# Prologue of a masked attention and graph kernel: copies by DMA, the diagonal by DMA, two PSUM buffers for mask tiles

**Profiler page.** One profiled execution on the slowest core, in us unless ns is written; L12 is line 12 of the kernel. 1 busy time (PEld: TensorE's weight loads), 2 busy tenths in 40 slices (PEclk: granted clock), 3 DMA queues, 4 the chain that ended last, 5 costly groups with the idle time before them and its releaser, 6 DMA issues.

```text
span 815.5 us, 22579 instructions
## 1 busy us (share of the span) xinstructions
PE 729.8 (89%) x9486; PEld 468.0 (57%) x9572; DVE 640.5 (79%) x1212; ACT 593.0 (73%) x558; POOL 460.0 (56%) x233
## 2 busy tenths in 40 slices
PE   2557789999999999999999999999999987788998
PEld 1333357565655666576556566755565655655456
DVE  7797888888789888988888788889888868665602
ACT  5876688888877888788788878888888989245110
POOL 1110566767666766686666767676767788534100
PEclk9879999999999999999999999999999989899999
DMA  9997889999989999999999999999999999890002
GB/s 277 386 421 280 254 174 188 212 188 216 205 188 193 217 205 195 202 205 208 209 190 208 205 197 199 203 207 190 244 209 209 217 216 194 178 187 21 1 27 78
DMA packets 335557, 163.10 MB, mean 200 GB/s; under 512 B 308960, under 2 KB 318048, under 8 KB 333408
## 3 DMA queue, kind: packets, MB, share of 16 engines
q1 hardware_dynamic: 335456, 161.65, 90.6%
HBM read 70.65 MB, written 14.16 MB: 104 GB/s over the span
## 4 chain that ended last, share of the span: by engine, by line
PE 59%; DVE 20%; issue 6%; DMA 5%; ACT 3%; POOL 3%; SPq 3%; DVEq 0%; ACTq 0%; POOLq 0%
DVE work L914 6%; PE aux_ps L1191 5%; PE aux_ps L1172 5%; PE aux_ps L1205 5%; DMA work<-work 4%; PE scores_ps L1278 4%; PE scores_ps L1279 4%; PE aux_ps L1209 4%; PE aux_ps L1347 3%; DVE aux_ps L897 3%; PE acc_ps L1247 3%; PE acc_ps L1245 3%; PE acc_ps L1246 3%; POOL work L586 3%; PE scores_ps L1280 3%
## 5 line engine op out<-in xcount | busy, mean ns | idle before, releaser
L586 POOL TENSOR_TENSOR work<-work 128x1024 f16<-128x1024 f32 x128 | 272.8, 2150 | 47.9 <-DMA work<-work 39.1
L615 POOL TENSOR_TENSOR work<-work 128x1024 f16<-128x1024 f32 x64 | 148.6, 2322 | 142.0 <-ACT work L733 141.9
L729 ACT ACTIVATE work<-scores_ps 128x1024 f32<-128x1024 f32 x128 | 130.3, 1018 | 98.1 <-PE scores_ps L1280 88.6
L897 DVE CUSTOM_DVE_ANT_0 aux_ps<-aux_ps,masks 128x1024 f32<-128x1024 f32 x120 | 146.7, 1233 | 44.8 <-PE aux_ps L1191 44.5
L914 DVE CUSTOM_DVE_ANT_0 work<-aux_ps,masks 128x1024 f32<-128x1024 f32 x128 | 155.9, 1218 | 19.6 <-POOL work L586 10.6
L733 ACT ACTIVATE work<-work 128x1024 f16<-128x1024 f32 x128 | 135.3, 1057 | 11.6
L657 ACT ACTIVATE work<-work,row_shift 128x2048 f32<-128x2048 f32 x64 | 127.1, 1987 | 0.0
L1301 PE MATMUL acc_ps<-values,work 128*128 128x65 f16 x1024 | 120.5, 193 | 5.2 <-DVE work L1087 3.6
L666 ACT ACTIVATE work<-work 128x2048 f16<-128x2048 f32 x64 | 121.2, 1894 | 0.0
L1305 PE MATMUL acc_ps<-values,work 128*128 128x65 f16 x1024 | 120.9, 196 | 0.0
L1303 PE MATMUL acc_ps<-values,work 128*128 128x64 f16 x1024 | 120.2, 193 | 0.0
(11 more groups left out here) (167 smaller groups left out, 1384.8 us busy)
## 6 DMA issues: line engine op xcount, KB each, us to landing
masks<-mask_rows SPq DMA_DIRECT2D x83, 512.0 KB, 4.4
work<-in_adj_dram SPq DMA_DIRECT2D x16, 1024.0 KB, 9.4
mask_rows<-packs SPq DMA_DIRECT2D x8, 512.0 KB, 6.8
mask_rows<-masks SPq DMA_DIRECT2D x8, 512.0 KB, 6.6
packs<-split_lo SPq DMA_DIRECT2D x28, 128.0 KB, 2.6
heads_kept<-head_out SPq DMA_DIRECT2D x28, 128.0 KB, 4.3
work<-work SPq DMA_TRANSPOSE x192, 4.4
work<-in_x_dram SPq DMA_DIRECT2D x4, 512.0 KB, 5.4
```

Source lines behind the costliest of these rows:

```text
L586: g_.tensor_tensor(row_lo_sb[:, cols], row_prob(r)[:, cols], row_hi_sb(r)[:, cols], ALU.subtract).then_inc(row_lo, 1)
L615: g_.tensor_tensor(prob_lo(n), prob(s), prob_hi(n), ALU.subtract).then_inc(lo_pool, 1)
L729: a.activation(prob(s), scores_flat, ACT.Exp).then_inc(exp_done, 1)
L897: v.tensor_tensor_reduce(out=aux_flat(n), in0=aux_flat(n), in1=rows[:, half * HALF:(half + 1) * HALF], scale=1.0, scalar=-3e38, op0=ALU.ad ...
```

**Starting point.**

| what | value |
|---|---|
| time, median of 3 | 821.56 us (820.24 to 821.58) |
| the profiled execution: its time, its span | 817.28 us, 815.5 us |
| PE busy | 729.8 us (89%) |
| DVE busy | 640.5 us (79%) |
| ACT busy | 593.0 us (73%) |
| POOL busy | 460.0 us (56%) |
| q1, the DMA queue: share of the 16 DMA engines | 90.6% |
| the last mask tile is in `mask_T`; first score matmul of head 0 | 72.2 us; 72.72 us |

**Task.**

```python
h = jnp.maximum(_layernorm(x, axis=-1), 0.0)          # x is 2048 x 256
adj1 = jnp.maximum(adj, eye)                          # adj is 2048 x 2048 of 0 and 1, fp32
q, k, v = h @ Wqs, h @ Wks, h @ Wvs                   # 8 heads, key width 64
scores = q @ k.T * 64 ** -0.5 + 0.01 * eye - 1e16 * (1.0 - adj1)
x = x + jnp.einsum('hqm,hmk,hko->qo', softmax(scores), v, Wo)
h = jnp.maximum(_layernorm(x, axis=-1), 0.0)
dis = (adj.sum(axis=1) + 1e-8) ** -0.5                # here adj has its own diagonal
x = x + ((dis[:, None] * adj * dis[None, :]) @ h) @ W.T + b
```

**Modification.** Four parts. The GpSimd copies of head 0's packed operands become DMAs, in SyncE's stream before the loads of adj's tiles 9 and 11 in order of loading, and the waits for them count 16 per DMA. The sum over each diagonal block goes, with its junk tile; `adj_diag` is read instead from adj in DRAM by one DMA of 2048 single elements, issued in head 4 at step 8. Its scaling changes to match. The transposed mask tiles alternate between `scores_ps` and `acc_ps`, so that a transpose waits for the copies of two tiles before.

```diff
+    adj_ends = bass.AP(tensor=adj.tensor, offset=0, ap=[[N + 1, P], [(N + 1) * P, NT], [1, 1]])
...
+        def mask_ps(c, half): return (scores_ps if c % 2 == 0 else acc_ps)[:, half, :].bitcast(bf16)
...
+            def pack_second(h, i):
...
+                sp.wait_ge(aux_done, job("proj", h, i) + 1)
...
+                if h >= 1:
+                    done = packs_dma
+                else:
+                    done = packs_half
+                sp.dma_start(qB(par)[0:64, cols], split_hi[0:64, :]).then_inc(done, 16)
+                sp.dma_start(kB(par)[0:64, cols], split_lo[64:128, :]).then_inc(done, 16)
+                if h == 0:
+                    return
...
             for j in range(NT):
+                if j in (9, 11):
+                    pack_second(0, (j - 9) // 2)
                 if j >= NA:
                     sp.wait_ge(mask_raw, j - NA + 1)
                 sp.dma_start(rows_in(j), adj_rows[TILES[j]]).then_inc(rows_loaded[j % NA], 16)
...
+                    if h == 4 and s == 8:
+                        sp.dma_start(adj_diag.rearrange("p (t o) -> p t o", o=1), adj_ends,
+                                     allow_slow_non_contiguous=True).then_inc(diag_loaded, 16)
...
-            def pack_second(i):
-
-                cols = slice(i * HALF, (i + 1) * HALF)
-                pool.wait_ge(aux_done, job("proj", 0, i) + 1)
-                g_.tensor_copy(qB(0)[0:64, cols], split_hi[0:64, :]).then_inc(packs_half, 1)
-                g_.tensor_copy(kB(0)[0:64, cols], split_lo[64:128, :]).then_inc(packs_half, 1)
...
                         if h == 0:
-                            dve.wait_ge(packs_half, 2 * i)
+                            dve.wait_ge(packs_half, 32 * i)
...
                 dve.wait_ge(mask_raw, j + 1)
-                if j >= 1:
-                    dve.wait_ge(mask_built, j)
-                link(v.tensor_tensor_reduce(out=diag_junk[:, :], in0=blk,
-                                            in1=id32[:, :], scale=1.0, scalar=0.0, op0=ALU.mult, op1=ALU.add,
-                                            accum_out=adj_diag[:, t:t + 1]))
-                settle()
...
                 if s == 7:
-                    link(v.tensor_scalar(adj_diag[:, :], adj_diag[:, :], 1.0 / BIG, None, ALU.mult))
+                    dve.wait_ge(diag_loaded, 16)
+                    link(v.tensor_scalar(adj_diag[:, :], adj_diag[:, :], 1.0, -1.0, ALU.mult, ALU.add))
...
                 pe.wait_ge(mask_built, AT[NR + c] + 1)
-                if c >= 1:
-                    pe.wait_ge(maskT_act if half == 0 else maskT_dve, c)
+                if c >= 2:
+                    pe.wait_ge(maskT_act if half == 0 else maskT_dve, c - 1)
                 for u in range(MP):
                     k = half * HALF + u * P
-                    last = m.transpose(scores_ps[:, half, :].bitcast(bf16)[:, u * P:(u + 1) * P],
+                    last = m.transpose(mask_ps(c, half)[:, u * P:(u + 1) * P],
                                        mask_buf(NR + c)[:, k:k + P], idb[:, :])
```

More of the change, by code:

```diff
@@ L184, in adj_preln_kernel @@
         head_out = sb("head_out", [P, NT, KD], fp32)
-        diag_junk = sb("diag_junk", [P, P], bf16)
         id32 = sb("id32", [P, P], fp32)
@@ L345, in adj_preln_kernel @@
         late_loaded = sem("late_loaded")
+        diag_loaded = sem("diag_loaded")
         x_parts = [sem(f"x_parts{i}") for i in range(4)]
@@ L426, in _ @@
                              Wvs[:, t * P:(t + 1) * P, :].rearrange("h p k -> p h k")).then_inc(w_loaded, 16)
+            def pack_second(h, i):
+                par, cols = h % 2, slice(i * HALF, (i + 1) * HALF)
+                sp.wait_ge(aux_done, job("proj", h, i) + 1)
+                if i == 0 and h == 1:
+                    masks_stored(sp)
+                    sp.wait_ge(maskT_filled, 2 * NCT)
+                if i == 0 and h > 1:
+                    sp.wait_ge(scores_ready, (h - 1) * ST)
+                if h >= 1:
[6 more added lines that the diff above has]
+                    return
+                sp.dma_start(qA(par)[64:128, cols], split_lo[0:64, :]).then_inc(packs_dma, 16)
             def store_mask(m):
@@ L473, in store_head @@
                     .then_inc(head_stored[b], 16)
[L475 to L486, removed]
             def heads_back(dst, part, n):
@@ L587, in row_low @@
                                      ALU.subtract).then_inc(row_lo, 1)
-            def pack_second(i):
-                cols = slice(i * HALF, (i + 1) * HALF)
-                pool.wait_ge(aux_done, job("proj", 0, i) + 1)
-                g_.tensor_copy(qB(0)[0:64, cols], split_hi[0:64, :]).then_inc(packs_half, 1)
-                g_.tensor_copy(kB(0)[0:64, cols], split_lo[64:128, :]).then_inc(packs_half, 1)
-            for i in range(2):
-                pack_second(i)
             masks_stored(pool)
@@ L650, in keep_mask_T @@
                 a.activation(mask_T[:, 0:MP, c * P:(c + 1) * P],
-                             scores_ps[:, 0, :].bitcast(bf16).rearrange("p (m q) -> p m q", q=P), ACT.Copy)\
+                             mask_ps(c, 0).rearrange("p (m q) -> p m q", q=P), ACT.Copy)\
                     .then_inc(maskT_act, 1)
@@ L874, in drain @@
                         else:
-                            dve.wait_ge(packs_half, 4)
+                            dve.wait_ge(packs_half, 64)
                     link(v.tensor_scalar(split_hi[:, :], aux_flat(n), 1.0 / WS, None, ALU.mult))
@@ L957, in keep_mask_T @@
                 v.tensor_copy(mask_T[:, MP:NT, c * P:(c + 1) * P],
-                              scores_ps[:, 1, :].bitcast(bf16).rearrange("p (m q) -> p m q", q=P))\
+                              mask_ps(c, 1).rearrange("p (m q) -> p m q", q=P))\
                     .then_inc(maskT_dve, 1)
@@ L1198, in fill @@
                         else:
-                            pe.wait_ge(packs_half, 4)
+                            pe.wait_ge(packs_half, 64)
                         if h == 1:
```

**Predicted.** VectorE was taken to bind the prologue, with the DMA engines full too. 8.8 us returned, less 5.1, 0.7 and 0.8, gave 2.2 us gained: 819.4 us, range 816.3 to 822.5.

**Effect.** The edit hardly moved the run time (+0.48%).

| | kernel before | changed kernel |
|---|---|---|
| median, 20 runs each | 819.21 us (814.00 to 826.59) | 822.77 us (817.80 to 833.44) |
| ratio, with its 95% interval | | 1.0048 [1.0024, 1.0071] |
| the profiled execution, its span | 815.5 us | 816.1 us |
| DVE busy | 640.5 us | 633.3 us |
| q1: packets, share | 335456, 90.6% | 337840, 91.2% |

The kernel became 0.48% slower, about 3.9 us (0.0048 x 819.21). The ratio leaves out the slow run of each kernel, over 1.5% above its fastest (826.59 and 833.44 us). A look is one profiled execution; the two shown here differ by only 0.6 us, since the stretch behind head 7's start took 190.9 us in the changed kernel (816.1 - 625.25) and 195.8 us in the one before. That stretch differs as much between two looks at one kernel (190.9 and 196.5 us for the changed one, 195.8 and 192.1 for the one before).

A forecast was written before the change was run, and what follows sets the result against it.

The forecast's parts named there:

- Buffers should hide most; I charge 0.7 us.: Head 4: the diagonal's 2048 elements take some 4 us of DMA time, mostly hidden by buffers; 0.7 us charged.
- 8.8 us returned in the prologue: Prologue: 3.0 us from faster VectorE copies, 4.8 from the removed diagonal sums, about 1 from the second PSUM buffer.
- 5.1 for VectorE's wait: Prologue: VectorE, ready at 36.4 us, waits for the first pair of DMAs until 41.5, so stands 5.1 us.
- 0.8 for a late load of adj: Prologue: the load of tile 11 now waits for the second half; 0.8 us taken off the gain.
- The prediction's way to slower: Pair lands past 45 us, diagonal's elements hold the transposes' queue all 4 us: 823.5 us; slower by over 0.2%: 0.15.
- The pair of copies lands at 41.5 us.: Prologue: first pair of DMAs, issued at 34.6 us behind loads of adj, lands at 41.5; second half starts then, not 38.26.
- VectorE its copies at 0.42 us instead of 1.17: Prologue: two copies in each projection half take 0.42 us, not 1.17 beside GpSimd's copies; 4 x 0.75 = 3.0 us return.
- The sums take 4.8 us: Prologue: removing the diagonal sum, about 0.37 us each, from some 13 tiles ahead of 68 us returns 4.8 us.
- the second PSUM buffer 1 us: Prologue: the second PSUM buffer lets the last transposes overlap their copies, returning about 1 us.
- The prologue ends 3.7 us earlier.: Prologue, whose end is the last mask copy at 72.2 us: all its gains and VectorE's wait together end it 3.7 us earlier.

**Why the prediction was wrong.**

The main cause of the loss, as far as the runs show one, is the DMA that reads adj's diagonal as 2048 single elements in head 4. Added alone to the kernel before, it made that kernel slower by a ratio of 1.0038 [1.0009, 1.0066], 3.1 us (0.0038 x 819.09). In the changed kernel it made the end of head 4 take 14.59 and 14.47 us in two looks (profiled executions), against 10.45 and 10.54 before. In the four looks at kernels with it that stretch took 11.6 to 14.6 us, in the six without it, or with the same bytes in 128 pieces, 10.4 to 10.8. The second cost is the pair of copies by DMA in each half of the prologue: with the copies back on GpSimd and the diagonal's DMA left in, the kernel took 818.19 us against 819.09, ratio 1.0003 [0.9967, 1.0039]. So the work that left VectorE could make up for one of the two costs, and not for both.

**"Buffers should hide most; I charge 0.7 us."** This step failed. It priced the DMA by its own transfer, some 4 us of DMA time, and took it that the buffers between the transposes and TensorE had room. They had almost none: already in the kernel before, VectorE waited 0.81 us for GpSimd at this place, and GpSimd 1.61 us for a transpose. The transpose issued behind the diagonal took 5.12 us and not 3.42, VectorE's masked row began 2.18 us later, TensorE idled for 1.99 us, and its granted clock fell to 0.50 for some 7 us (the levels are 2.4 and 1.2 GHz). The clock and further waits doubled the damage, to 4.14 us; the second look has 1.71 us and 4.02 the same way. The forecast added 8.8 us returned in the prologue, took off 5.1 for VectorE's wait, 0.7 for this DMA and 0.8 for a late load of adj, and got 2.2 us. With 4.1 in place of 0.7 the same sum is -1.2: slower and not faster. The prediction's way to slower named the held up queue and 4 us at full PE; it left out the clock. It also added up wrongly: by its own terms a pair that lands at 45 us makes VectorE stand for 8.6 us, and 8.8 - 8.6 - 4.0 - 0.8 is -4.6, so 826.2 us and not the 823.5 given.

**The pair of copies lands at 41.5 us.** The mechanism was right, the size was off: VectorE went on at 43.42 us, after 7.17 us of waiting, where the forecast had it wait 5.1; in six looks at kernels with these DMAs it went on at 43.42 to 44.73. The Trainium skill, DMA: Bandwidth & Descriptors, Queues, rings and completion order, says that each DMA engine takes the descriptors of a ring in ring order. The trace agrees: 256 KB issued from 34.26 us landed by 43.4, behind the loads of adj. The load of tile 11, for which 0.8 us was taken off, was issued at 47.08 us and not at 40.39. With the copies back on GpSimd the first score matmul came at 69.02 us, against 71.05 to 74.03 in five looks with the copies by DMA and no sums, and head 1 began at 152.65 us, against 154.10 to 156.94. So the copies by DMA cost more than they gave, although they did give VectorE its copies at 0.42 us instead of 1.17, as forecast.

**The sums take 4.8 us, the second PSUM buffer 1 us.** Right in kind, too large: with the sums gone, two buffers, and the copies on GpSimd as before, the first score matmul came 3.7 us earlier (69.02 and 72.72 us), where these two terms add up to 5.8. With the sums put back beside the copies by DMA head 1 began 2.42 us later, in one look. Why the rest did not come back is not shown: in that look only one of the sums stands just ahead of the wait for the DMAs, so the wait can't have hidden half of them. No run takes the second buffer alone.

**The prologue ends 3.7 us earlier.** It was 1.67 us at the first score matmul in one look, and in a second look that matmul came 1.3 us later than in the kernel before. Even the 1.67 us were not kept: at head 1 they were 0.78. The loads of adj behind the second pair of copies were issued later, the last at 56.95 us and not at 53.85, and from 64 to 68 us the DMA share was 1.02 where it had been 0.51. The last store of a mask was issued earlier (73.12 us, before 74.75), but GpSimd's fill of a row of the next operands, which waits for those stores, began at 82.44 us and not at 80.69, and TensorE stood 5.22 us for GpSimd's first low part, against 1.53 before.

**What stays open.** The 0.48% is not all accounted for. The end of head 6 took 10.32 and 10.16 us in two looks at the kernel before and 11.1 to 15.4 in eight looks at all others, whether or not they had the diagonal's DMA or the changed prologue. VectorE waited 0.49 us for GpSimd there in the kernel before, 2.93 in the longest, where the granted clock fell to 0.71. That is the same chain, with the loads of the last weights in front of the transposes; what tips it was not found. Nor do the medians of the pair that differs by the diagonal's DMA alone stand apart (821.30 with it, 822.04 without). In the one look at the kernel with the DMA added alone, VectorE's row was only 0.23 us late and the clock's fall made the rest of the 1.75 us, so for the 3.1 us of that kernel the late transposes are not shown to be the way. So the DMA's own share of the 3.9 us rests on the end of head 4 (1.2 to 4.1 us more in the four looks with it) and on the run that added it alone (3.1 us); how much the copies by DMA add, and the rest, is not assigned.

**What to carry to other kernels.**

Price a small DMA by its pieces and by what is queued behind it, not by its bytes: 8 KB in 2048 pieces held up the transposes, 8 KB in 128 pieces did not. Where the share of DMA stands near 1.00 and TensorE is near full, as in head 4 here, a wait of 2 us can cost 4, since the clock can fall with it; look for the place where an engine waits only just in time. Moving copies from an idle engine to a DMA queue that is full puts whoever waits for them behind everything in the queue: here VectorE stood 7.17 us for 256 KB.

**What was not expected of the hardware.**

- A masked row that VectorE began 2.18 us late, behind a late transpose, and the fall of TensorE's clock behind it cost 4.14 us in the trace of the changed kernel, at the end of one head, and nothing was won back: the changed kernel, 0.41 us ahead at step 14 of head 4, was 3.76 us behind at step 14 of head 6.
- VectorE's copies of 64x1024 fp16 took 0.42 us with GpSimd idle and 1.17 beside its copies. The Trainium skill, SBUF — State Buffer, SBUF: two separate sides, calls the pair of ports that the two share an exclusive lock; the trace agrees in that the 1.17 went to 0.42 once GpSimd's copies were gone.
- Two looks at one and the same program differed by 3.76 us from head 7's start to ScalarE's next pass over `scores_ps` (158.69 and 154.93 us), so one profiled span says nothing on a change of half a per cent here. Between 690 and 770 us the mean granted clock was 0.89 in the one and 0.97 in the other. The marks inside the heads say more: from step 0 to step 14 of heads 2 to 5 all ten looks took 67.57 to 67.87 us, and the ends of heads differ.
